# Gathers that read their indices from the full neighbour table, in written-out steps

## The diff under test

Only GpSimd's last part changes. The hardware loop over pairs of steps becomes 16 steps written out when the program is built, so every gather of every step is an instruction of its own. The copy of a step's 16 indices to a small buffer `idx_c` is gone, with its semaphore and the wait on it, and each gather reads its column of indices from `nb_all` directly.

```diff
-        idx_ready = sem("idx_ready")
...
-        idx_c = sr("idx_c", [P, 2, 4 * KNN], U32, "right")
...
             pool.wait_ge(nb_ready, NG)
             pool.wait_ge(yw_stored, 16 * NG)
-            with pool.Fori(0, (NT // 4) // 2) as half_s:
-                s = half_s * 2
-                for par in range(2):
-
-                    pool.wait_ge(gsum_done, s + par + 1)
-                    pool.tensor_copy(idx_c[:, par, :], nb_all[:, ds((s + par) * (4 * KNN), 4 * KNN)]
-                                     ).then_inc(idx_ready, 1)
-                    pool.wait_ge(idx_ready, s + par + 1)
-                    apart(pool)
-                    for k in range(4 * KNN):
-                        pool.indirect_dma_start(
-                            rows4[:, par, k, :], None, yw_table,
-                            bass.IndirectOffsetOnAxis(ap=idx_c[:, par, k:k + 1], axis=0)
-                        ).then_inc(gathered[par], 16)
+            for step in range(NT // 4):
+                par = step % 2
+                pool.wait_ge(gsum_done, step + 1)
+                for k in range(4 * KNN):
+                    at = step * (4 * KNN) + k
+                    pool.indirect_dma_start(
+                        rows4[:, par, k, :], None, yw_table,
+                        bass.IndirectOffsetOnAxis(ap=nb_all[:, at:at + 1], axis=0)
+                    ).then_inc(gathered[par], 16)
```

## The program it belongs to

```python
def _lap_mul(A, x):
    d = 1.0 / jnp.sqrt(jnp.sum(A, axis=-1))
    return d[:, None] * (A @ (d[:, None] * x))
z = _lap_mul(A, x) @ W1 + b1
z = jax.nn.leaky_relu(z, negative_slope=0.1)
sq = jnp.sum(z * z, axis=-1)
d2 = jnp.maximum(sq[:, None] + sq[None, :] - 2.0 * (z @ z.T), 0.0)
S = jnp.exp(-jnp.sqrt(d2 + 1e-10) / (2.0 * sigma))
ranks = jnp.argsort(jnp.argsort(-S, axis=-1), axis=-1)
S = jnp.where(ranks < k, S, 0.0)              # k = 4: four neighbours of each node
A2 = S + A
out = _lap_mul(A2, x) @ W2 + b2
x = _layernorm(x + out, axis=-1)
```

## Baseline

| | us |
|---|---|
| median of 3 runs | 3045.73 |
| lowest, highest | 3041.25, 3045.87 |
| span of the profiled execution | 3047.7 |
| PE busy in that span | 2660.3 (87%) |
| DVE (VectorE) busy | 2225.1 (73%) |
| POOL (GpSimd) busy | 1521.1 (50%) |
| ACT (ScalarE) busy | 644.2 (21%) |
| POOL busy with the gathers (L493, 256 of them) | 249.0 |
| DMA, mean over the span | 217 GB/s |

### One profiled run, no edit

The page is one execution under the profiler, slowest core; times in us unless marked ns, Lnnn a source line. Parts: engine busy times, 40 slices in busy tenths (PEclk is TensorE's granted clock), DMA queues, the critical chain, the costliest instruction groups (busy, mean ns, idle before and its releaser), DMA issues. The chain is left out here.

```text
span 3047.7 us, 25287 instructions
## 1 busy us (share of the span) xinstructions
PE 2660.3 (87%) x7776; PEld 1470.3 (48%) x7776; DVE 2225.1 (73%) x2360; ACT 644.2 (21%) x874; POOL 1521.1 (50%) x629
## 2 busy tenths in 40 slices
PE   0377899999999997767689999999999999998794
PEld 0133344444444445545456666666666666543342
DVE  5888876756331127999998988989989889822376
ACT  0000000000010004444333333333333333300000
POOL 0000000000000008989887777777777777667775
PEclk9788999999999998988899999999999999998897
DMA  9999978776477751000024444444444444598794
GB/s 371 395 395 405 371 311 338 315 291 268 179 252 280 282 205 49 0 7 1 14 78 174 181 174 172 179 165 182 184 175 183 172 179 172 200 355 292 262 338 137
DMA packets 123137, 661.86 MB, mean 217 GB/s; under 512 B 14256, under 2 KB 39344, under 8 KB 47536
## 3 DMA queue, kind: packets, MB, share of 16 engines
q1 hardware_dynamic: 87456, 623.09, 52.5%
q0 software_dynamic: 9344, 20.99, 2.2%
q10 hardware_dynamic: 26256, 16.84, 1.9%
HBM read 652.48 MB, written 8.39 MB: 217 GB/s over the span
## 5 line engine op out<-in xcount | busy, mean ns | idle before, releaser
L426 POOL TENSOR_TENSOR y<-y,sqb 128x2048 f32<-128x2048 f32 x256 | 1171.4, 4586 | 293.4 <-ACT y L556 292.4
L556 ACT ACTIVATE y<-gb 128x1024 f32<-128x1024 f32 x512 | 519.3, 1024 | 918.6 <-PE gb L767 688.8
L1001 DVE MAX8 cand<-y 128x8 f32<-128x2048 f32 x256 | 583.5, 2279 | 90.4 <-POOL y L426 79.2
L783 PE MATMUL pp<-a_ring,ycur 128*128 128x512 f32 x1408 | 632.5, 592 | 0.0
L765 PE MATMUL gb<-zTh,stat_h 128*128 128x512 f32 x1024 | 491.3, 480 | 125.0 <-ACT y L556 123.4
L1006 DVE FIND_INDEX8 cand_at<-cand,y 128x8 uint32<-128x2048 f32 x256 | 584.5, 2283 | 1.5 <-issue 1.5
L889 DVE TENSOR_TENSOR acc<-acc,ring 128x2048 f32<-128x2048 f32 x202 | 463.0, 2292 | 156.3 <-DMA ring<-adjb 154.4
L415 POOL TENSOR_TENSOR d_c<-rs_c,neghalf 128x4 f32<-128x4 f32 x16 | 45.5, 2842 | 769.8 <-ACT rs_c L509 769.8
L766 PE MATMUL gb<-zTl,stat_h 128*128 128x512 f32 x1024 | 415.3, 406 | 0.0
L767 PE MATMUL gb<-zTh,stat_l 128*128 128x512 f32 x1024 | 414.3, 405 | 0.0
L783 PEld LDWEIGHTS pp<-a_ring,ycur 128*128 128x128 f32 x1408 | 265.8, 189 | 267.2 <-issue 253.7
(11 more groups left out here) (106 smaller groups left out, 1247.1 us busy)
## 6 DMA issues: line engine op xcount, KB each, us to landing
ring<-adjb SPq DMA_DIRECT2D x308, 1024.0 KB, 9.5
a_ring<-adjb SPq DMA_DIRECT2D x176, 1024.0 KB, 6.5
a_tail<-adjb SPq DMA_DIRECT2D x80, 1024.0 KB, 6.8
aggT<-adjb SPq DMA_DIRECT2D x26, 1024.0 KB, 12.5
ystage<-x ACTq DMA_DIRECT2D x8, 512.0 KB, 8.8
yw_table<-xw_g POOLq DMA_DIRECT2D x8, 512.0 KB, 7.7
rows<-yw_table,idx_c POOLq DMA_INDIRECT x256
xb<-x ACTq DMA_DIRECT2D x8, 512.0 KB, 8.1
```

Source lines behind the costliest of these rows:

```text
L426: pool.tensor_tensor(keys[:, q, :], keys[:, q, :], sqb[:, q * QW:(q + 1) * QW], ALU.add).then_inc(quarter_keyed, 1)
L556: ins = act.activation(keys[:, q, (h % 2) * HW:(h % 2 + 1) * HW], gb[:, 2 * (h % 2):2 * (h % 2) + 2, :].rearrange("p a b -> p (a b)"), ACT ...
L783: mm = pe.matmul(pp[:, par, c, :], ycur[:, k * D:(k + 1) * D], a[:, jt * BLK:(jt + 1) * BLK], start=(k == 0), stop=(k == GT - 1))
L1001: dve.max(cand[:, k % 2, q * TOP:(q + 1) * TOP], keys[:, q, :]).then_inc(knn_step, 1)
```

## Measured

Change in run time: -0.28%.

The changed kernel takes 3037.01 us (median of 11 runs, 3030.36 to 3041.62), the kernel before 3045.73 us (median of 11, 3041.25 to 3048.96). The ratio is 0.9972, with a 95% interval of 0.9965 to 0.9980: faster by 0.28%, or 8.7 us between the medians. The profiled execution has a span of 3037.0 us. The executions of the changed kernel lie up to 11 us apart, so the difference of two profiled spans is less exact than that of the medians.

A forecast was written before the change was run, and what follows sets the result against it. The prediction took GpSimd's serial chain of 256 gathers to bound the kernel's end. Removing the index copy would save 16 x 0.72 = 11.5 us, with nothing more from the loop, giving 3034 us, range 3028 to 3044 us.

The forecast's parts named there:

- GpSimd's chain sets the end: Last stage: GpSimd issues 256 gathers one after the other; what it saves moves the end by as much.
- the step boundary would become a plain gap: Start of each of GpSimd's 16 steps: without the copy the 1.02 us becomes 0.30 us, saving 0.72 us per step.
- leaving the hardware loop saves nothing more: GpSimd's last stage: the loop's branches show no visible gap, so removing them saves nothing more.
- a written-out stream could stall GpSimd at every second step: Fetching the 256 written-out gathers stalls GpSimd, 8 x 4.5 = 36 us, time about 3070 us; chance of slower 0.14.
- the sum over all 16 steps: GpSimd's last stage: 0.72 us saved at each step's start, 16 x 0.72 = 11.5 us in all.
- one extra long gap: GpSimd's written-out gathers: a single extra stall would leave the time at 3038 to 3039 us.

## Afterwards

### Why the prediction was right, and which term was off

The main cause of the measured 8.7 us (3045.73 to 3037.01 us, ratio 0.9972): GpSimd issues the gathers in one unbroken chain that sets the end of the kernel, and 16 times in it the gathers waited for the result of a copy of their indices. Without the copy the gap at a step's start is 0.30 us instead of 1.02 us. At two of the 16 places the chain waited for landings anyway, and the 0.72 us were not saved there.

**That GpSimd's chain sets the end, and that what it saves reaches the end in full: right.** In the two profiled executions the end of the last gather moved by 10.63 us (3027.68 to 3017.05) and the end of the span by 10.7 us. With one gather fewer in each step the last gather's end moved by another 31.5 us and the span by 30.9 us, so the other engines had slack for far more than this change took.

**That the step boundary would become a plain gap, saving 0.72 us per step, 11.5 us in all: right in the trace.** Each of the 15 later boundaries measures 0.30 us, and the first gather starts 0.96 us earlier in the span. The forecast split the 1.02 us into 0.21 us of copy and 0.81 us until its result may be read. A kernel that keeps the copy at the same place, but makes it one step early so that nobody waits for its result, took 3038.96 us (0.9981 of before, 0.9972 to 0.9990), and its gather starts 0.38 us after the copy's start. So of the 0.72 us that the copy costs, 0.64 go with the wait for its result, and 0.08 are left when the copy stays without that wait. The Trainium skill, in the GPSIMD Engine Reference, section 2.1 (Instruction dispatch), asks for a wait on the producer's completion semaphore where one Pool instruction reads partitions that another of GpSimd's cores wrote in the Pool instruction before. The kernel before has this wait, and no run here left such a wait out. The kernel with the copy made a step early has it too, but there it is met before GpSimd reaches it: 0.16 us of gap after the copy, against 0.81 us where it is not yet met.

**That leaving the hardware loop saves nothing more: right.** With the steps written out and the copy left in, the kernel took 3045.66 us, 0.9998 of before (0.9989 to 1.0007), and the boundary had its 1.01 us.

**That a written-out stream could stall GpSimd at every second step (about 3070 us): it did not happen.** The forecast knew of one long gap in the kernel before, of 4.49 us; there are two, of 3.66 and 4.49 us, and the changed kernel has as many, at the same two gathers. Nor are they waits for code that is being fetched: in the changed kernel the DMA view of the two gaps (2823.5 to 2829 us and 2971 to 2977 us) shows no packet of an instruction queue, and neither does that of the two gaps of the kernel before.

**The size: 11.5 us forecast, 8.7 us between the medians, 6.1 to 10.7 us by the interval.** The term that was mis-sized is the sum over all 16 steps, because the forecast took the change of the long gaps before two gathers as zero. They were read as something that happens or does not, and in fact they stretch: 3.66 and 4.49 us in the kernel before, 5.21 and 5.17 us in the changed one. In the profiled pair 2.2 us of the saving are given back there. The reason is in when such a gap ends. These are the last gather of a step, the sum of that step, and the gather after the gap, in the changed kernel:

```profile
2821.42 0.94 POOL L486 DMA_INDIRECT rows<-yw_table,nb_all  x1 [0.31 <-issue]
...
2827.15 0.88 DVE L1076 TENSOR_SCALAR y<-rows,s_c 128x128 f32 x4 [16.63 <-DMA rows<-yw_table,nb_all]
2828.82 0.94 POOL L486 DMA_INDIRECT rows<-yw_table,nb_all  x1 [5.21 <-issue]
```

and in the kernel before:

```profile
2826.57 0.94 POOL L493 DMA_INDIRECT rows<-yw_table,idx_c  x1 [0.31 <-issue]
...
2831.49 0.87 DVE L1083 TENSOR_SCALAR y<-rows,s_c 128x128 f32 x4 [13.96 <-DMA rows<-yw_table,idx_c]
2833.15 0.95 POOL L493 DMA_INDIRECT rows<-yw_table,idx_c  x1 [3.66 <-issue]
```

In both, GpSimd goes on 1.66 to 1.67 us after that sum starts, and the sum waits for the landing of the step's last gather. In the six kernels with 16 gathers a step this distance is 1.59 to 1.82 us at both places, while the gap itself ranges from 2.23 to 5.21 us. So the gap lasts until earlier gathers have landed. That reading rests on the fixed distance; no run changed the landing alone.

With it the 2.2 us fall into two parts. The copy at the start of a step lies between the last gather and the end of such a gap, so taking it out only makes GpSimd wait 0.72 us longer: nothing is saved at two of the 16 steps, 1.4 us in all, and the sum that the forecast should have had is 14 x 0.72 = 10.1 us. The other 0.8 us come from the landings. From the end of the last gather to the start of the sum it took 3.98 us before and 4.79 us after at the first place, 4.88 and 4.82 us at the second. This time varies from kernel to kernel without an order that the runs explain: in the kernel written out with the copy it was 2.39 and 3.61 us, its gaps measured only 2.23 and 3.22 us, and its span is for that reason only 6.5 us longer than the changed kernel's. The load of the DMA engines doesn't explain it either: the loads of the matrix took 82.9% of their time around the changed kernel's first gap (2824 to 2829 us), and 87.2% around the much shorter one of the kernel written out with the copy (2826 to 2832 us). What is left between 10.1 and 8.7 us lies within the interval.

That the forecast gave 3038 to 3039 us for one extra long gap, close to what was measured, is luck: no gap was added.

**What stays open: why it is these two gathers.** It isn't the code, since the loop has the gaps at the same gathers. It isn't the count of all gathers, since with 2 and with 8 spare gathers ahead the places did not move within the steps. It isn't the place within the steps alone, since with 15 gathers a step there was no such gap at all, and the gather at that place started 3.2 us before the sum of the step before.

### What to carry to other kernels

Where one engine's instruction stream is the chain that sets the end, look at what stands between its long instructions: a copy of 0.21 us that the next instruction waits for cost 0.72 us here at each of 14 of its 16 places, and nothing at the two where the engine had a longer wait ahead anyway. Such a copy can be dropped, when the loop that needs it is written out, or made one step early, which brought nearly the same (0.9981 against 0.9972 of the time before); writing the loop out alone brought nothing. A sum of gaps is too large when the chain holds waits for transfers: here two of them ended with a landing and took back the 0.72 us that was saved just ahead of each.

### What the runs showed of the hardware that was not expected

- Two long idle times of GpSimd between gathers, 2.2 to 5.2 us each, at the 114th and the 226th of 256, which end 1.6 to 1.8 us after the start of the vector engine's sum that the landing of the step's last gather releases, and which were gone with 15 gathers a step: that saved 9.8 us over and above the missing gathers.
- A gather of 0.94 us that starts during the vector engine's sum of two SBUF tensors of 128x1024 is stretched, to as much as 1.98 us:

```profile
3003.78 1.22 DVE L1124 TENSOR_TENSOR xb<-xb,b2b 128x1024 f32<-128x1024 f32 x1
3003.84 1.97 POOL L486 DMA_INDIRECT rows<-yw_table,nb_all  x1 [0.30 <-issue]
```

The Trainium skill, SBUF — State Buffer, section "SBUF: two separate sides", says that VectorE and GpSimd share one pair of ports under an exclusive lock, which a VectorE operation with two SBUF inputs takes against a GpSimd operation that reads SBUF. The pair of rows agrees, with 1.03 us more for the gather. So do the other stretched ones: in the kernel before and the changed one 12 gathers were stretched beside this operation, to 1.30 to 1.98 us, and each ended 0.80 to 0.82 us after the operation, whenever it had started. A gather that was already under way when the operation began kept its 0.94 us. No run here took the vector operation away.
